# Weights laid out transposed by the host, sums over partitions by products with ones, and the first chunk in token halves

## The edit

The host hands the weights over transposed and cut into the pieces in which they are used, so the transposes on TensorE and the copies behind them are gone. A feed-forward piece is made ternary in two passes: VectorE multiplies it by the reciprocal of the scale and adds 1.5 * 2^23, in place (`round_to`), and ScalarE takes the sign of that less the same constant, straight into the weight matrix (`sign`). The float32 source pieces stay in their buffers until then; pieces 0 to 3 of the down matrix are loaded twice, first for the sum and again for rounding. Six of the 24 signs are taken in the first body, the other 18 in a body of its own for chunk 1, "second", where they are placed between steps of the feed-forward part. Sums over partitions are products with a matrix of ones; the guard scale comes from the sum of the maxima of the partitions instead of their maximum. In the first body queries, attention outputs and their halves go in two halves of 256 tokens. The low halves of x for the first two chunks and of the probabilities in the first two bodies move from VectorE to GpSimd. Of the 24 absolute sums VectorE keeps two (it had four); four of ScalarE's move into the second body.

```diff
-        wt = [("WT", 0, n) for n in range(3 * KD)]
-        return wt[:4] + q + lg[:4] + wt[4:] + lg[4:] + v + wo
+        return q + wo
...
+        ASUM_DVE = (0, 1)
+        ASUM_ACT = (2, 3, 4, 16, 17, 5, 18, 19, 6, 7) + tuple(range(8, 16)) + tuple(range(20, 24))
+        TERN_ORDER = (0, 8, 1, 9, 4, 12, 2, 10, 5, 13, 3, 11, 6, 14, 22, 23, 16, 17, 7, 15, 20, 21, 18, 19)
...
+        def matrix(n):
+            w, q = n // NPIECE, n % NPIECE
+            if w < 2:
+                return (tu, tg)[w][:, :, 256 * q:256 * q + 256]
+            return td[:, 2 * q:2 * q + 2, :]
...
             body(0, "first", True, False, True)
-            with eng.Fori(1, NCH - 1) as i:
+            body(1, "second", True, True, True)
+            with eng.Fori(2, NCH - 1) as i:
...
+                sp.dma_start(x_in[:, t, :], xv[0, :, t, :]).then_inc(x0_loaded[t], 16)
+            for h in range(2):
+                sp.dma_start(raw_q[:, 1024 * h:1024 * h + 1024], Wq[:, 1024 * h:1024 * h + 1024]).then_inc(wq_loaded[h], 16)
+            sp.dma_start(small_in[:, :], small).then_inc(small_loaded, 16)
...
+                transpose_rows(XT, t, split_buffers("first", 0, t)[1], x0_t[t])
+                if t == 1:
+                    sp.dma_start(raw_o, Wo).then_inc(wo_loaded, 16)
+                    load_ffn(0, Wu, 0, 1)
+            load_ffn(0, Wu, 2, 3, 4)
+            for t in range(TT):
+                sp.wait_ge(x0_t[t], 16)
+            load_ffn(2, Wd, 0, 1)
+            load_ffn(0, Wu, 5)
+            load_ffn(2, Wd, 2, 3)
+            load_ffn(0, Wu, 6, 7)
+            load_ffn(1, Wg, *range(NPIECE))
...
-                def ternary(n):
-                    if n == 0:
-                        pe.wait_ge(idents, 2)
-                        pe.wait_ge(lat_lo, 1)
-                    pe.wait_ge(tern_ready, n + 1)
-                    if n >= 2:
-                        pe.wait_ge(tp_evicted, n - 1)
-                    for b in range(8):
-                        o = ((b % 4) * 2 + b // 4) if n < 16 else b
-                        last = pe.transpose(tpb[n % 2][:, o * P:(o + 1) * P], tern[n][:, b * P:(b + 1) * P], id16[:, :])
-                    last.then_inc(tp_done, 1)
...
+                def total(dst, src, ready, n, done):
+                    pe.wait_ge(ready, n)
+                    pe.matmul(dst, ones[:, :], src, start=True, stop=True).then_inc(done, 1)
...
+                    if kind == "second" and e % 2 == 0 and not half:
+                        pe.wait_ge(tern_ready, after_tern(e // 2, NPIECE + e // 2))
...
+                    total(guard_sums(0), mg[:, 0:2], mg_ready, 1, ma_ready)
+                    for m in range(KD):
+                        q_half(m, 0)
+                    q_half(0, 1)
+                    logits(0, 1)
+                    for m in range(1, KD):
+                        q_half(m, 1)
...
+                    weigh_half(0)
+                    wo(0)
+                    wo(1)
+                    wait(pe, l_ready, i, 8, 8)
+                    total(weight_sum(0), tot[:, 0:1], tot_ready, 1, tota_ready)
+                    weigh_half(1)
+                    wo(2)
+                    pe.wait_ge(tern_step, 1)
...
                 def weights_hi(w):
-                    if w < 2:
-                        act.wait_ge(scales, w + 1)
-                    for m in range(KD):
-                        act.wait_ge(wt_done, KD * w + m + 1)
-                        act.activation(wT[w][0][:, :, m * P:(m + 1) * P], blocks("WT", 0, KD * w + m), ACT.Copy,
-                                       scale=up[:, WSCALE[w]:WSCALE[w] + 1]).then_inc(wt_hi, 1)
+                    act.wait_ge(scales, 1 if w == 0 else 2)
+                    for k in range(KD):
+                        act.activation(wT[w][0][:, k, :], (raw_q, raw_v, raw_o)[w][:, k * D:(k + 1) * D], ACT.Copy,
...
                 def sign(n):
-                    w, q = n // 8, n % 8
-                    act.wait_ge(tern_scale, w + 1)
-                    slot_free(act, n)
-                    act.activation(tern[n], stages[w][q], ACT.Sign, bias=hw[:, w:w + 1]).then_inc(sign_ready, 1)
-                def evict_ternary(n):
-                    act.wait_ge(tp_done, n + 1)
-                    w, q = n // 8, n % 8
-                    if w < 2:
-                        dst = (tu, tg)[w][:, :, 256 * q:256 * q + 256]
-                        src = tpb[n % 2].rearrange("p (k e) -> p k e", k=KD)
-                    else:
-                        dst = td[:, 8 * (q % 2):8 * (q % 2) + 8, (q // 2) * P:(q // 2 + 1) * P]
-                        src = tpb[n % 2].rearrange("p (j d) -> p j d", j=8)
-                    act.activation(dst, src, ACT.Copy).then_inc(tp_evicted, 1)
+                    act.wait_ge(rounded, after_tern(n))
+                    act.activation(matrix(n), source(n), ACT.Sign, bias=nmagic[:, 0:1]).then_inc(tern_ready, 1)
+                def q_half(m, h):
...
+                SIGN_AT = {0: (13,), 1: (3, 11), 3: (6,), 4: (14,), 8: (22, 23), 9: (16, 17), 11: (7, 15), 12: (20, 21), 14: (18,)}
+                SUM_AT = {2: (4,), 3: (5, 6), 4: (7,)}
...
-            def all_maxima(g):
-                pool.wait_ge(mg_ready, g + 1)
-                pool.partition_all_reduce(ma[:, 2 * g:2 * g + 2], mg[:, 2 * g:2 * g + 2], P, RMAX).then_inc(ma_ready, 1)
-            all_maxima(0)
-            def all_sum(w):
-                pool.wait_ge(tot_ready, w + 1)
...
-            def below(n):
-                w, q = n // 8, n % 8
-                if n in BELOW_DVE or n in BELOW_ACT:
-                    return
-                pool.wait_ge(tern_scale, w + 1)
-                slot_free(pool, n)
-                pool.tensor_scalar(tern[n], stages[w][q], nhw[:, w:w + 1], None, ALU.is_lt).then_inc(below_ready, 1)
...
+                def probs_lo(t):
+                    wait(pool, p_hi, i, TT, t + 1)
+                    half = prob_halves(kind, t)
+                    pool.tensor_tensor(half[:, 1, :], Pb, half[:, 0, :], ALU.subtract).then_inc(p_lo, 1)
...
-            def ternarise(n):
-                w, q = n // 8, n % 8
-                if n in BELOW_DVE:
-                    slot_free(dve, n)
-                    dve.tensor_scalar(tern[n], stages[w][q], nhw[:, w:w + 1], None, ALU.is_lt).then_inc(own_below, 1)
-                    dve.wait_ge(own_below, BELOW_DVE.index(n) + 1)
-                elif n in BELOW_ACT:
-                    dve.wait_ge(sign_ready, BELOW_ACT.index(n) + 1)
-                else:
-                    dve.wait_ge(below_ready, n + 1 - sum(m < n for m in BELOW_DVE + BELOW_ACT))
-                dve.scalar_tensor_tensor(out=tern[n], in0=stages[w][q], scalar=hw[:, w:w + 1], in1=tern[n],
-                                         op0=ALU.is_gt, op1=ALU.min if n in BELOW_ACT else ALU.subtract).then_inc(tern_ready, 1)
+            def round_to(n):
+                w, src = n // NPIECE, (again_d if n >= 2 * NPIECE else stages[n // NPIECE])[n % NPIECE]
+                if w == 2:
+                    q = n % NPIECE
+                    dve.wait_ge(w_loaded[n], 32 if q < 4 else 16)
+                dve.tensor_scalar(src, src, iw[:, w:w + 1], MAGIC, ALU.mult, ALU.add).then_inc(rounded, 1)
             def ffn_scales():
-                dve.tensor_scalar(cu[:, :], sw[:, 0:1], 0.5 / XS, None, ALU.mult)
...
-                    for t in range(TT):
-                        s1_lo(0, t)
...
+                    abs_sum(0)
+                    abs_sum(1)
+                    maxes(0, 0)
+                    maxes(0, 1)
+                    slots(0)
+                    replace(0, 0)
+                    replace(0, 1)
...
+                    round_to(0)
+                    sums(3)
+                    select(3)
+                    ln1_biases(1)
+                    y_a(0)
+                    y_a(1)
+                    y_b(0)
+                    y_b(1)
+                    tern_total(1)
+                    y_c(0, 0)
+                    y_c(0, 1)
+                    tern_scale_of(1)
+                    round_to(8)
+                    t2_lo(0, 0)
+                    t2_lo(0, 1)
+                    round_to(1)
+                    round_to(9)
+                    round_to(4)
+                    round_to(12)
+                    y_a(2)
                     y_a(3)
-                    t2_lo(0, 1)
                     y_b(2)
                     y_b(3)
+                    round_to(2)
                     y_c(0, 2)
+                    y_c(0, 3)
+                    round_to(10)
+                    round_to(5)
+                    round_to(13)
                     t2_lo(0, 2)
...
+                    AFTER = {0: [(round_to, 3), (round_to, 11)], 1: [(round_to, 6), (round_to, 14)], 2: [(maxes, 0, 0), (maxes, 0, 1)],
+                             3: [(slots, 0), (replace, 0, 0)], 4: [(replace, 0, 1), (sums, 0)], 5: [(tern_total, 2), (maxes, 1, 0)],
```

(182 more changed lines are left out.)

693 lines of the change are left out of this document (386 added, 307 removed).

## The computation

```python
def attn(x):                      # 16 heads of 32, 64 latent keys, top 4
    Q = (x @ Wq.T + bq) ...; V = (x @ Wv.T + bv) ...
    logits = einsum('bhtd,lhd->bhtl', Q, latent) / sqrt(32)
    topk_logits, topk_idx = top_k(logits, 4)
    w = softmax(topk_logits)
    selected = latent_h[head, topk_idx]
    out = (einsum('bhtk,bhtkd->bhtd', w, selected) + V) ...
    return out @ Wo.T + bo

def ternary_quant(w):             # on W_up, W_gate (2048x512), W_down (512x2048)
    scale = mean(|w|) + 1e-8
    return clip(round(w / scale), -1, 1) * scale

def ffn(x):
    h = silu(x @ wu.T) * (x @ wg.T)
    return h @ wd.T

x = x + layernorm(attn(layernorm(x)))
x = x + layernorm(ffn(layernorm(x)))
```

## Where the time went without the edit

| | before |
|---|---|
| median of 3 runs | 1113.44 us (1112.1 to 1115.9) |
| profiled execution | 1114.89 us, span of the trace 1113.0 us |
| mean granted TensorE clock | 0.947 of full speed |
| PE (TensorE) busy | 992.7 us, 89% |
| DVE (VectorE) busy | 757.6 us, 68% |
| ACT (ScalarE) busy | 514.3 us, 46% |
| POOL (GpSimd) busy | 539.3 us, 48% |

### Its profile

How to read it: one execution, slowest core, us unless ns; L and a number is a source line. 1 busy time by engine, 2 the same in 40 slices (tenths; PEclk the granted TensorE clock), 3 DMA queues, 4 the chain that set the end, 5 groups by cost and what they waited for, 6 DMA issues and landing times.

```text
span 1113.0 us, 18367 instructions
## 1 busy us (share of the span) xinstructions
PE 992.7 (89%) x5876; PEld 490.3 (44%) x5876; DVE 757.6 (68%) x2698; ACT 514.3 (46%) x793; POOL 539.3 (48%) x436
## 2 busy tenths in 40 slices
PE   2433368999999999999999999999999999989997
PEld 1222234544454445444554445444544454435443
DVE  6479666796569936993689576974699368926331
ACT  3368554453455345444455344534544454523331
POOL 1145424355545653566546544655456545643332
PEclk7765589899999999999999999999999999999999
DMA  7921242122431243113402232133312420222001
GB/s 224 361 95 39 39 85 53 43 39 57 86 86 19 38 113 90 24 32 91 97 27 38 70 85 72 24 66 80 95 19 38 100 61 2 39 49 57 9 1 38
DMA packets 152452, 74.65 MB, mean 67 GB/s; under 512 B 136769, under 2 KB 136769, under 8 KB 151361
## 3 DMA queue, kind: packets, MB, share of 16 engines
q1 hardware_dynamic: 152384, 73.95, 27.2%
HBM read 31.99 MB, written 8.39 MB: 36 GB/s over the span
## 4 chain that ended last, share of the span: by engine, by line
PE 80%; DVE 8%; issue 5%; ACT 4%; DMA 2%; POOL 1%; SPq 1%; POOLq 0%; DVEq 0%; ACTq 0%
PE ug L568 39%; PE ug L583 19%; PE ring L486 12%; PE ring L551 6%; PE ring L513 2%; PE ring L538 1%; ACT ug L734 1%; DMA row<-in_L_attn_latent_keys 1%; DVE halves L1294 1%; DMA hT<-in_L_ffn_W_up 1%; DVE Lr L1274 1%; DVE ugt L1153 0%; DVE row L1342 0%; DVE sty L1345 0%; DVE stx L1365 0%
## 5 line engine op out<-in xcount | busy, mean ns | idle before, releaser
L568 PE MATMUL ug<-X1T,TU 128*128 128x512 f16 (+1 forms) x1152 | 246.8, 358 | 6.6 <-DMA X1T<-halves 5.6
L568 PE MATMUL ug<-X1T,TG 128*128 128x512 f16 (+1 forms) x1152 | 246.2, 357 | 0.0
L994 POOL TENSOR_TENSOR hT<-ugt,hT 128x512 f16<-128x512 f32 x128 | 168.9, 1319 | 155.3 <-ACT hT L827 155.3
L583 PE MATMUL ug<-TD,hT 128*128 128x512 f16 x960 | 210.7, 379 | 0.0
L820 ACT ACTIVATE ugt<-ug,cu 128x512 f32<-128x512 f32 x128 | 88.0, 687 | 230.1 <-PE ug L568 229.0
L568 PEld LDWEIGHTS ug<-X1T,TU 128*128 128x128 f16 x1152 | 111.4, 98 | 115.5 <-issue 6.3
L568 PEld LDWEIGHTS ug<-X1T,TG 128*128 128x128 f16 x1152 | 113.4, 98 | 109.3
L1237 DVE SCALAR_TENSOR_TENSOR ugt<-ugt,ug 128x512 f32<-128x512 f32 x128 | 87.4, 683 | 106.1 <-ACT ugt L820 104.7
L583 PEld LDWEIGHTS ug<-TD,hT 128*128 128x128 f16 x960 | 93.4, 98 | 115.0 <-issue 3.4
L1274 DVE MATCH_REPLACE8 Lr<-v,Lb 128x68 f32<-128x68 f32 x512 | 102.3, 211 | 0.0
L1301 DVE BATCH_NORM_STATS2 stf<-ug 128x6 f32<-128x512 f32 x30 | 20.8, 694 | 111.6 <-PE ug L583 111.6
(11 more groups left out here) (176 smaller groups left out, 1509.7 us busy)
## 6 DMA issues: line engine op xcount, KB each, us to landing
x_in<-in_L_attn_hidden_states SPq DMA_DIRECT2D x8, 1024.0 KB, 5.9
out_dram<-Lr SPq DMA_DIRECT2D x32, 256.0 KB, 3.2
x<-in_L_attn_hidden_states SPq DMA_DIRECT2D x28, 256.0 KB, 3.3
hT<-in_L_ffn_W_up SPq DMA_DIRECT2D x8, 512.0 KB, 7.7
hT<-in_L_ffn_W_down SPq DMA_DIRECT2D x8, 512.0 KB, 4.1
TD<-in_L_ffn_W_gate SPq DMA_DIRECT2D x4, 512.0 KB, 11.7
TU<-in_L_attn_Wq SPq DMA_DIRECT2D x1, 1024.0 KB, 7.8
TG<-in_L_attn_Wv SPq DMA_DIRECT2D x1, 1024.0 KB, 9.1
```

Of the source, the lines that this page charges most:

```text
L568: last = pe.matmul(ug[:, 2 * (e % 2) + s, cols], w[:, k, e * P:(e + 1) * P], X1T[:, b, k, cols], start=(k == 0 and b == 0), stop=(k == KD ...
L583: last = pe.matmul(down_bank(kind, t), hT[:, a, e, t * P:(t + 1) * P], td[:, e, :], start=(e == 0 and a == 0), stop=(e == NE - 1 and a == 1))
L994: pool.tensor_tensor(hT[:, 1, e, :], ugt[:, 2 + e % 2, :], hT[:, 0, e, :], ALU.subtract).then_inc(h_lo, 1)
```

## On the chip

New time over old: 0.959, so faster.

| | before | after |
|---|---|---|
| median | 1113.37 us | 1068.08 us (1067.32 to 1068.46, 4 runs) |
| ratio | | 0.959, 95% interval 0.9572 to 0.9607 |
| span of the trace | 1113.0 us | 1066.6 us |
| mean granted TensorE clock | 0.947 | 0.966 |
| PE / DVE busy | 992.7 / 757.6 us | 973.9 / 731.8 us |

The kernel is 45.3 us faster. The page after has these lines of busy tenths, now in slices of 26.7 us (to set beside the earlier trace rows); TensorE is past its idle stage about two slices earlier.

The account below looks back on a forecast made before the run. TensorE was taken to set the pace from about 190 us, with VectorE busiest in the earlier stretch that the change acts on. From 1113 us, 60 us gained there and 7 us given back made 1060 us, range 1040 to 1084.

Parts of the forecast that it names:

- The first full product: First full feed-forward product, behind the transposed x1: predicted to start near 135 us instead of 194.6 us, 60 us earlier.
- The loss in the second body: Second body: 14 roundings, 18 signs and four sums more make products wait for pieces; 7 us given back.
- the term that explained the 60 us: Before the first full product: VectorE's about 130 us of work falls to some 84 us, ScalarE's to 80 us.
- 41 us of comparing passes: VectorE, before the first full product: 24 comparing passes at 1.3 us and 13 first passes at 0.75 us gone, about 41 us.
- 14 us of low halves and sums: VectorE, before the first full product: low halves given to GpSimd (12 us) and two sums (2 us) gone.
- 7 us of new roundings: VectorE, before the first full product: six to ten roundings come in, about 7 us.
- 24 copies: ScalarE, before the first full product: loses 24 copies at 1.0 us and gets six signs, put at 80 us.
- 84 us of work: VectorE's work left before the first full product, some 84 us, mainly top-k steps (64 replaces at 0.2 us and their loads).
- 20 us of start: Start of the kernel: loads, scales and the cold first queries, 20 us.
- 25 us of tail: Before the first full product: output projection, two layer norms and a transpose, 25 us, partly overlapped.

## Review

### Why the prediction's time was right and its mechanism wrong

The main cause of the gain is the replacement of GpSimd's five reductions over partitions by products with ones. Done alone on the kernel before, it took 22.7 of the 45.3 us (1091.62 us against 1114.27 us); undone alone in the changed kernel it cost 49.2 us (1117.24 us against 1068.08 us), more than the whole gain. A reduction is busy for 0.4 us, but GpSimd stands still for 6 to 10 us before it and 7 to 10 us after it, at the turn from ordinary instructions to the reduction and back. At each such turn the trace has a pair of MODIFY_POOL_CONFIG instructions, and there are no others but one pair at the start of the program, the only one that the changed kernel has. The low halves of the queries are made on GpSimd, the logits need them, and so in the kernel before 21.5 us of these gaps stood in the chain of waits between 36.9 and 62.8 us, and 30.2 us in the whole chain up to the first full feed-forward product.

The Trainium skill, "GPSIMD Engine Reference", section 2.1 "Instruction dispatch", says that the first call to a freshly loaded GpSimd routine pays a code load of about 6 us, counted from MODIFY_POOL_CONFIG, that no profile instruction shows. The gaps ahead of the reductions agree, at 5.8 to 7.0 us in nearly all cases and 10.1 us once. The traces show a second gap on the way back to ordinary instructions, and both at every turn, not at the first alone.

- **The time.** 1060 us was forecast, from 1040 to 1084 us, and 1068.08 us measured. The first full product was forecast 60 us earlier, near 135 us, and came at 134.1 us instead of 194.6 us. The loss in the second body (attention of the second chunk beside the feed-forward part of the first) was put at 7 us and was 10.3 us.
- **The step that failed** is the term that explained the 60 us by work taken from VectorE (41 us of comparing passes, 14 us of low halves and sums, less 7 us of new roundings) and from ScalarE (24 copies). VectorE was to be busy for 84 us ahead of the first full product, which leaves 51 us of idle time; it was busy for 95 us and idle for 39 us. The two errors cancel, so that the 135 us came out right is luck. The terms as written, 84 us of work, 20 us of start and 25 us of tail, make 129 us, and less with an overlap. The reductions had no term in the sum at all: their gaps are no busy time of any engine, and the forecast was built from busy time. What it took for an idle remainder around VectorE's work held the largest single item.
- **Transposes and copies.** With the 192 transposes and 24 copies of the feed-forward pieces alone gone the kernel took 1110.75 us, a ratio of 0.9989 (0.9976 to 1.0003), 3 us at most. The copies that the forecast booked as a saving of ScalarE's were hidden almost wholly. On top of the products with ones the same edit gave 3.3 us.
- **Passes behind the first product.** With all 16 up and gate pieces made ternary ahead of it again, the changed kernel took 1079.66 us, 11.6 us more. So it is worth about 12 us there that seven signs and six roundings come later and that TensorE doesn't wait for all 16 pieces at its first product.
- **The loss in the second body.** The forecast laid it on roundings and signs between the hidden steps. Of the 10.3 us, 8.2 us are more idle time of TensorE and 2.1 us are slower products, at a granted clock of 0.96 instead of 0.97. With the roundings and signs of all 16 up and gate pieces moved ahead of that body TensorE idled 2.4 us less in it, but it took 136.5 us (136.9 us with them), as its products took 2.0 us longer: TensorE had waited 11.9 us just before and began it at the lower clock (0.50 of full speed). So these passes are worth some 2 us of idle time. Giving the four low halves of the probabilities back from GpSimd to VectorE took 4.7 us off it and 5.8 us off the kernel (1062.29 us), though VectorE is the busier engine. A low half of 2.3 us stood in GpSimd's line ahead of a step of the softmax for which ScalarE waits, and the next hidden step's tanh stands behind that on ScalarE. The forecast had no term for what the low halves cost on GpSimd. Of the other 5.6 us the passes above may hold some 2 us. For the rest no cause was isolated; the down pieces' passes, sums and loads, which only this body has, are candidates, and none was tested alone.
- **What stays open.** Products and layout together give 1088.32 us; the changed kernel is 20.2 us below that. Some 12 us are the later passes. The rest, about 8 us, is shared by the token halves, the attention weights that come transposed and the cheaper passes, among them five comparing passes of GpSimd (17.2 us of its time) that are gone as well, and was not taken apart. Nor do the single effects simply add: the reductions cost 22.7 us in the kernel before and 49.2 us in the changed one. In the changed one more of what the first stage waits for is on GpSimd (the low halves of x, of the queries and attention outputs by halves, of the probabilities). With the reductions put back there, its first half product came 42.7 us later with 60.2 us of gaps around four reductions, and the fifth stood in the second body, which grew by 8.3 us. That this placement is why they cost twice as much is an argument from the chain and was not tested.

### What to carry to other kernels

Price an operation by the distance from the end of the instruction before it to the start of the one after it on its engine, not by its busy time: here 0.4 us of reduction held GpSimd for some 14 us. Sums over partitions of a few columns did better as a product with ones (0.4 to 0.6 us here). Where the reduction must stay on GpSimd, it should pay to put such instructions next to each other, as the first two of the kernel before were, which had no gap between them but the wait for their operand, and away from a stage whose chain runs through that engine; neither was tested as a change. When busy times explain only a part of a stage, read the "issue" pieces of the chain before you book the rest to the busiest engine. And a sum that comes out right says little while its idle remainder is not taken apart: here it was 12 us too large and the work 11 us too small.

### What the runs showed of the hardware

- GpSimd's turn from ordinary instructions to a partition reduction cost 5.8 to 7.0 us in most cases (10.1 us once, and 10.4 us back, in a stretch of 24 us in which the DMA engines moved 385 GB/s), and the turn back 7.0 to 10.4 us. Two reductions in a row paid once.
- A product with ones that stands behind other products in TensorE's order makes its reader wait for those too: in the changed kernel VectorE idles 10.8 us for one (0.5 us with its weight loads) that is placed behind the first chunk's output projection. This wait is still there.
- In the changed kernel the granted clock of the second body was 0.96, and 0.99 with GpSimd's four low halves moved to VectorE, where TensorE had shorter idle times. Of the 4.7 us that the body got shorter, 2.2 us are products that took less time and 2.5 us are idle time.
